# A paired, unchecked register load for window addresses, and dense products ahead of the pair's sums, in a two-layer graph network

## The diff under test

Three places on VectorE load base addresses: `add_pair` and `add_dense` two, the second sweep's `step` one. In each, `value_load` (one load and one check of the range per address) gives way to one load of all the addresses, without the check. In TensorE's `step` of the first sweep, `multiply` moves from after the pair's sums and the look-ups to the front of the slot; so in slots 5, 7, 9 and 11 the products come ahead of `sum_pair`, and no longer stand between it and `turn_pair`.

```diff
+def window_bases(nc, held, width):
+    return nc.values_load_multi_w_load_instructions(
+        held, engines=[mybir.EngineType.DVE], min_val=0, max_val=NPAD - width,
+        skip_runtime_bounds_check_because="a window's base is held to this range when it is made")[1]
...
                 pair = gathered(i, u) and u % 2 == 1
+                if u in products and not last_turn(i):
+                    multiply(r, i, products[u])
                 if pair:
                     sum_pair(r, i, u)
                 if not last_turn(i):
                     for c in look_ups.get(u, ()):
                         look_up(r, i, c)
-                    if u in products:
-                        multiply(r, i, products[u])
                 if pair:
                     turn_pair(r, i, u)
...
-                bases = [dve.value_load(m.base_i[0:1, bass.ds(t + s, 1)], min_val=0, max_val=NPAD - W) for s in range(2)]
+                bases = window_bases(nc, m.base_i[0:1, bass.ds(t, 2)], W)
...
-                bases = [dve.value_load(m.base8_i[0:1, bass.ds(i * CHUNKS + c, 1)], min_val=0, max_val=NPAD - WD) for c in chunks]
+                bases = window_bases(nc, m.base8_i[0:1, bass.ds(i * CHUNKS + chunks[0], len(chunks))], WD)
...
-                base = dve.value_load(m.base_i[0:1, bass.ds(t, 1)], min_val=0, max_val=NPAD - W)
+                base, = window_bases(nc, m.base_i[0:1, bass.ds(t, 1)], W)
```

## The computation

```python
def _L0_gnn_ref(x, edge_src, edge_dst, edge_vals, ...):
    msgs = edge_vals[:, None] * x[edge_src]
    agg = jax.ops.segment_sum(msgs, edge_dst, num_segments=N)
    y = agg + eps_weight * x
    h = relu(batchnorm(y @ w1.T, gamma1, beta1))
    ...
def _L1_gnn_ref(node_in, edge_attr, edge_len_emb, ..., edge_src, edge_dst):
    src = node_in[edge_src]
    ...
    messages = msg_ang * msg_rad
    agg = jax.ops.segment_sum(messages, edge_dst, num_segments=node_in.shape[0])
    return agg / sqrt(NUM_NEIGHBORS)
deg = maximum(segment_sum(ones(dst.shape), dst, num_segments=6250), 1.0)
h = maximum(layernorm(x), 0.0)
x = x + _L0_gnn_ref(h, src, dst, edge_weight, deg ** -0.5, ...)
h = maximum(layernorm(x), 0.0)
x = x + _L1_gnn_ref(h, edge_attr_4, edge_attr_10, ..., src, dst)
```

## Baseline

| what | value |
|---|---|
| median of 3 runs | 4231.56 us (4223.64 to 4232.4) |
| the profiled execution, its time and its span | 4227.56 us, 4225.7 us |
| busy: PE, DVE, ACT, POOL | 3149.6, 1859.4, 773.8, 2869.5 us |
| gathers of the first sweep (L715) | 1212, 972 ns each, 1178.0 us |
| gathers of the second sweep (L1097) | 1612, 1007 ns each, 1623.4 us |
| dense products (L736) | 2450, 601.1 us |
| a turn of the first sweep: its first look-up product starts | 902.32 us, then 971.26 us |

### Profiler output for the unedited kernel

How to read it: one execution, slowest core, us unless ns; L and a number is a source line. 1 busy time by engine, 2 the same in 40 slices (tenths; PEclk the granted TensorE clock), 3 DMA queues, 4 the chain that set the end, 5 groups by cost and what they waited for, 6 DMA issues and landing times. The chain is left out here.

```text
span 4225.7 us, 66363 instructions
## 1 busy us (share of the span) xinstructions
PE 3149.6 (75%) x14944; PEld 2126.3 (50%) x14944; DVE 1859.4 (44%) x5768; ACT 773.8 (18%) x2103; POOL 2869.5 (68%) x2879
## 2 busy tenths in 40 slices
PE   6776777686768677755687877777777777777778
PEld 5454545454545454533455554555455455545547
DVE  7333333333333333347544444444444444444443
ACT  4211111111111111115311111111111111111110
POOL 2666667676767676742677777777777777777772
PEclk9898989898989898977778788887888887888888
DMA  5333333232323232325433333333333333333335
GB/s 182 114 91 89 91 89 97 88 96 88 96 88 96 87 97 88 96 69 168 131 106 105 106 106 105 105 108 105 106 107 106 105 105 106 106 105 105 106 106 157
DMA packets 237752, 444.58 MB, mean 105 GB/s; under 512 B 90540, under 2 KB 141808, under 8 KB 237468
## 3 DMA queue, kind: packets, MB, share of 16 engines
q0 software_dynamic: 135552, 370.33, 29.6%
q1 hardware_dynamic: 95408, 66.46, 5.4%
q10 hardware_dynamic: 6636, 6.40, 0.4%
HBM read 410.33 MB, written 32.64 MB: 105 GB/s over the span
## 5 line engine op out<-in xcount | busy, mean ns | idle before, releaser
L1097 POOL DMA_INDIRECT rows<-h_tab,idx x1612 | 1623.4, 1007 | 497.1 <-issue 429.1
L715 POOL DMA_INDIRECT rows<-g_tab,idx x1212 | 1178.0, 972 | 574.6 <-issue 361.8
L1128 PE MATMUL bank<-rows,work 128*128 128x256 f32 x3232 | 1088.5, 496 | 466.9 <-DMA rows<-h_tab,idx 464.4
L1128 PEld LDWEIGHTS bank<-rows,work 128*128 128x128 f32 x3232 | 769.4, 250 | 677.8 <-issue 545.8
L736 PE MATMUL bank<-big,work 128*128 128x256 f32 x2450 | 601.1, 397 | 0.0
L1193 DVE TENSOR_TENSOR scratch<-scratch,fc 128x256 f32<-128x256 f32 x406 | 173.5, 427 | 802.3 <-ACT scratch L1154 800.5
L726 PE MATMUL bank<-big 128*128 128x392 f32 x800 | 369.1, 596 | 203.1 <-DVE big L901 194.8
L736 PEld LDWEIGHTS bank<-big,work 128*128 128x128 f32 x2450 | 462.1, 195 | 103.6 <-issue 42.8
L1164 ACT ACTIVATE work<-bank 128x64 f32<-128x64 f32 x404 | 90.5, 224 | 1628.1 <-PE bank L1128 1628.1
L726 PEld LDWEIGHTS bank<-big 128*128 128x128 f32 x800 | 156.5, 221 | 374.7 <-issue 352.3
L1108 PE MATMUL bank<-scratch 40*128 40x256 f32 x812 | 318.9, 476 | 7.8 <-PEq L1399 7.3
(11 more groups left out here) (175 smaller groups left out, 2485.8 us busy)
## 6 DMA issues: line engine op xcount, KB each, us to landing
rows<-h_tab,idx POOLq DMA_INDIRECT x1612
rows<-g_tab,idx POOLq DMA_INDIRECT x1212
scratch<-in_emb_rows SPq DMA_DIRECT2D x101, 80.0 KB
xh_tab<-rows SPq DMA_DIRECT2D x25, 256.0 KB, 2.2
g_tab<-big SPq DMA_DIRECT2D x25, 256.0 KB, 2.3
big<-xh_tab SPq DMA_DIRECT2D x5, 1280.0 KB, 14.2
x_tab<-rows SPq DMA_DIRECT2D x25, 256.0 KB, 2.1
h_tab<-rows SPq DMA_DIRECT2D x25, 256.0 KB, 2.2
```

Of the source, the lines that this page charges most:

```text
L715: pool.indirect_dma_start(out=m.rows[:, a, j, :], out_offset=None, in_=m.g_tab, in_offset=bass.IndirectOffsetOnAxis(ap=m.idx[:, q, J * a + ...
L1097: pool.indirect_dma_start(out=m.rows[:, a, j, :], out_offset=None, in_=m.h2_tab, in_offset=bass.IndirectOffsetOnAxis(ap=m.idx[:, q, J * a ...
L1128: last = nc.tensor.matmul(sums[b], m.sel[:, b, j, :, :].rearrange("p c n -> p (c n)"), m.rows[:, a, j, :], start=(j == 0), stop=(j == J - 1))
```

## Expected

The first sweep was taken as bound by a loop through TensorE, ScalarE and VectorE. Shorter loads less uncovered evictions were taken as 3.7 us a turn, 93 us in all, giving 4139 us, between 4070 and 4205.

## Timing with the edit

The edit saved 4.0% of the run time.

The kernel took 4061.18 us (median of 4 runs, 4058.84 to 4063.65) against 4229.52 us before: a ratio of 0.9604, 95% interval 0.9587 to 0.962, or 168 us less.

A forecast was written before the change was run, and what follows sets the result against it.

The forecast's parts named there:

- sum of what the change removes: First sweep, VectorE: shorter loads save 0.8 to 0.9 us each, 12 us a turn, not all of it counting.
- four evictions: First sweep, ScalarE between sums and turn: no longer covered by products, 0.9 us each with hand-overs, 3.6 us a turn.
- What bounds the first sweep: Gathers wait some 9 us a turn for a loop through TensorE, ScalarE and VectorE; at most about 220 us winnable.
- What a load saves: Before each group of window additions: 0.8 us for one load with two addresses, 0.8 to 0.9 us saved, 14 times a turn.
- What the order costs: First sweep: products moved ahead leave ScalarE's evictions uncovered, four times a turn, adding 3.6 us.
- the strongest way to the other side: Load's cost stays in latency, VectorE gains little, 3.6 us of evictions count fully 25 times: 4320 us; chance of slower 0.08.
- What the loads and the order bring without the fetch: First sweep: last addition at about 959 instead of 962.7, taken as 3.7 us a turn, 93 us in all.
- The second sweep: Paced by its gathers, whose waits for sums are 0.3 us each, so its shorter load buys nothing.

## Afterwards

### Why the prediction was wrong: the loop it named, with one term left out

The prediction said 4139 us, 4070 to 4205; the measured time is 4061, 168 us less than before and not 93. The step that failed is its sum of what the change removes: it counted the loads and four evictions, and put VectorE's idle time at each turn's jump at nothing, without a reason. That term measured 2.7 us a turn, 65 us in all. The main cause is the loop through VectorE in the first sweep, as forecast, but it got shorter in two ways, and the prediction counted one: the loads got shorter, and the loop's program got short enough not to be fetched again in every turn. The second alone is worth some 65 us: with the changed kernel's loop left as it is but laid 88 instructions further on in the program, over four pieces of instructions, the time was 4138.8 us; with as long a filling that leaves it over three, 4072.9 us.

- **What bounds the first sweep: right.** The prediction had GpSimd's gathers idle some 9 us a turn for a loop through TensorE, ScalarE and VectorE, with at most about 220 us to win. The gathers' waits for sums fell from 212.7 to 68.5 us in all, 144 us, and the gathers themselves stayed at 972 and 975 ns.

- **What a load saves: right.** 0.8 us was put for one load with two addresses, 0.8 to 0.9 us saved. VectorE's idle time ahead of a pair's addition went from 1.78 to 0.86 us. Two checked loads and their registers took 1.40 us in the queue, the one unchecked load 0.66 us.

- **What the jump costs: the term that was missing.** The prediction did not mention VectorE's idle time at the turn's end. It was 2.88 us on average, 2.79 us at least, put down to "issue", ahead of the turn's first copy, in every turn: the wait for the loop's own instructions. It was visible before the change, as 142 packets in the instruction queue and 69.2 us of "issue" ahead of 24 copies; behind the 25th turn, where the loop doesn't jump back, the next copy came 0.1 us after the branch. Two checks and a load for every pair of additions are also instructions: without them the loop has 316 instead of 400. The gap is 0.30 us now, and a turn 2.70 us shorter than with the fetches (63.86 against 66.56 us), 65 us in 24 turns.
  The Trainium skill says the same under "Runtime: NRT & Kernel Launch", section "Instruction fetch mechanics": a jump whose target isn't in the window of pages held forces a fetch before execution goes on. The trace agrees on that, with 2.6 us a jump (2.88 less 0.30); it differs on the size, 8192 bytes every 128 instructions here against blocks of 16 KiB and 256 instructions there, and the measurement decides.

- **What the order costs: wrong in its sign.** The prediction charged 3.6 us a turn for four evictions that the products no longer cover. TensorE does wait there, 0.68 us each time, 2.7 us a turn. But the products now fill a wait that the prediction didn't have: with the short loads alone TensorE reached the sums before their rows had landed, 101.6 us in 52 waits, and with the order as well 4.0 us in 2. On top of the short loads the order gains 39 us (4100.5 to 4061.2 us). In the traces 23 us of that are shorter waits of the gathers for sums, and 18 us are shorter gathers (990 to 975 ns), which the prediction didn't have either. Without the short loads the order is worth nothing (4227.3 against 4228.6 us), though TensorE waits as long for the evictions then, 69.4 us in all. So the strongest way to the other side, 4320 us, was wrong too: uncovered evictions cost nothing there. That this is because TensorE waits for VectorE anyway fits the traces, and was not tried by itself.

- **What the loads and the order bring without the fetch: nearly the forecast, in part by luck.** With both changes but the loop fetched as before, a turn was 66.56 us against 69.75 us, so 3.2 us where 3.7 us were forecast. The evictions were charged 0.9 us a turn too high and the filled wait was not counted; what made up for it no run separates. TensorE's granted clock rose too, from a mean of 0.88 of 2.4 GHz over the 24 turns of before to 0.91 here (both are mixtures of stretches at 2.4 and at 1.2 GHz); whether that helped or only followed is open. It was 0.92 without the fetches.

- **The second sweep: wrong.** It was said to win nothing, as its gathers set its pace. They do, but with only its load changed the kernel got 15 us faster (ratio 0.9965, interval 0.9954 to 0.9976), because the gathers themselves went from 1007 to 997 ns. A gather's time is not a constant. In the trace of before, the gathers that start while VectorE's multiplication of a 128x512 tile runs take 1173 ns on average (1250 ns where some 420 ns of it are left, 989 ns where 157 ns are left); those during which one starts take 960 ns. What the gathers of the first kind take beyond 957 ns, the median of all, adds up to 60.9 us before, 45.8 us after and 46.1 us with only this load changed: 15 of the 16 us. With the shorter load more of them start near the multiplication's end: 151 instead of 61 start 500 ns or more into its 692 ns. No run moved the multiplication by itself.
  The Trainium skill, under "SBUF — State Buffer", section "SBUF: two separate sides", says that VectorE and GpSimd share a pair of ports: a VectorE instruction with two inputs in SBUF and a GpSimd instruction that reads SBUF lock each other out, and the one that starts later waits. The trace agrees for gathers that start later. It does not for multiplications that start later, which take 692 ns as the others do, and no run here shows the port.

- **The rest, about 7 us, wasn't counted:** the short last turn adds sixteen dense results and two pairs one after the other, and from the start of the 25th turn to the second sweep the time fell by 11.1 us, of which 4.0 us are the 25th turn's own.

Added up: 65 us for the fetch, 76 us for loads and order in 24 turns, 11 and 16 us for the rest, less 1 us at the start: 167 us of 167.6 us.

### What to carry to other kernels

Idle time put down to "issue" at the first instruction of a loop's body, in every pass, and packets in the instruction queue in step with the passes, meant here that the loop was fetched again; look for both before costing a change that adds or removes instructions, since a check on a register is also an instruction. A change of order is worth what its covered wait costs at that moment: the same move was worth 0 us with the old loads and 39 us with the new. And a stretch that one engine paces can still get faster by moving another engine's work, if the pacing instruction's duration varies with what runs beside it.

### What was unexpected of the hardware

- Five packets of 8192 bytes a turn, two at the jump and the others 127 to 132 instructions apart, come when VectorE's loop lies over four pieces of 128 instructions, be it with 400 instructions or with 316; over three pieces none come. The price was a gap at the jump of 2.9 to 3.3 us on average instead of 0.3 us. What decides is where the loop lies, not its length alone: moving the same 316 instructions by 88 places cost 66 us.
- One load of two registers took 547 ns and one of one register 304 ns, so joining two loads gains little (609 to 547 ns); the check's two instructions, 0.29 us an address, are the larger part.
- A gather that starts while VectorE's multiplication of a 128x512 tile runs takes up to some 400 ns longer (1362 ns on average with 532 ns of it left, before), and one during which it starts takes 960 ns, no longer than those beside none (975 ns).
